# Conv input and PSUM banks in the pixel order row, column, tile instead of tile, row, column

### What does this kernel compute?

```python
xw = x.reshape(B, C, H // 8, 8, W // 8, 8).transpose(0, 2, 4, 1, 3, 5).reshape(-1, C, 8, 8)
qkv = einsum('oi,bihw->bohw', qkv_w, xw) + qkv_b[None, :, None, None]
qkv = conv_general_dilated(qkv, dw_w, (1, 1), padding='SAME', feature_group_count=3 * C, ...) + dw_b
q, k, v = split(qkv, 3, axis=1)                       # each to (tile, 6 heads, 16, 64)
q, k = q / norm(q, axis=-1), k / norm(k, axis=-1)     # over the 64 pixels of a tile
attn_ch = softmax(einsum('bhcn,bhdn->bhcd', q, k) * temperature)
attn_sp = softmax(einsum('bhcn,bhcm->bhnm', q, k) + bias)
out = einsum('bhcn,bhnm->bhcm', einsum('bhcd,bhdn->bhcn', attn_ch, v), attn_sp)
```

### What was edited?

The pixels of `xa`, `xb`, `xr` and the conv banks now stand by row, column, tile: element (row * 8 + column) * 8 + tile. A shift by one column is then a shift by 8 elements inside a row of 64, and the shifted views are runs of 56 or 64 elements. The host hands in `x_pix` in the same order; `x_chan` and the output keep the order by tile. ScalarE's two passes for q and k read the bank in its order and write by tile. `v_sb` stays in the new order, and GpSimd's `double_v` reads it with a step of 8 elements. The `xr` transfers are now one run in each partition.

```diff
+        ROW = WS * NW
+        def by_place(ap):
+            return ap.rearrange("p (n w) -> p n w", w=NW)
+        def placed(ap):
+            return ap.rearrange("p (w n) -> p n w", n=NP)
...
-                nc.scalar.activation(dst[:, u % 2, :], conv_ps[j][0:C, :], ACT.Copy,
+                nc.scalar.activation(placed(dst[:, u % 2, :]), by_place(conv_ps[j][0:C, :]), ACT.Copy,
                                      scale=unscale[0:C, j:j + 1]).then_inc(done[name], 1)
                 after(act, sum_name, u - 1)
-                nc.scalar.activation(qk_sq[:, sq_half, :], conv_ps[j][0:C, :], ACT.Square,
+                nc.scalar.activation(placed(qk_sq[:, sq_half, :]), by_place(conv_ps[j][0:C, :]), ACT.Square,
...
-                v2 = v_sb[2 * PC:C, c % XB, :].rearrange("p (k c) -> p k c", c=WS)
-                p0, dst, src = ((0, slice(1, WS), slice(0, WS - 1)), (2 * PC, slice(0, WS - 1), slice(1, WS)))[i]
+                v2 = v_sb[2 * PC:C, c % XB, :].rearrange("p (r m) -> p r m", m=ROW)
+                left, right = slice(0, ROW - NW), slice(NW, ROW)
+                p0, dst, src = ((0, right, left), (2 * PC, left, right))[i]
...
                 nc.gpsimd.tensor_scalar(v_twice[:, :, :, :],
-                                        per_window(v_sb[:, s % XB, :]).unsqueeze(2).to_broadcast([C, NW, 2, NP]),
+                                        v_sb[:, s % XB, :].rearrange("p (n w) -> p w n", w=NW).unsqueeze(2)
+                                        .to_broadcast([C, NW, 2, NP]),
                                         1.0, 0.0, ALU.mult, ALU.add).then_inc(done["v_twice"], 1)
...
-                        pool.dma_start(per_window(xr[(dy + 1) * E:(dy + 2) * E, side, :])[:, :, r0 * WS:r1 * WS],
-                                     per_window(xa[2 * E:C, side, :])[:, :, (r0 + dy) * WS:(r1 + dy) * WS])\
+                        pool.dma_start(xr[(dy + 1) * E:(dy + 2) * E, side, r0 * ROW:r1 * ROW],
+                                     xa[2 * E:C, side, (r0 + dy) * ROW:(r1 + dy) * ROW])\
...
-                    dst = grid(conv_ps[j][:, :])[:, :, r0:r1, c0:c1]
+                    def grid(ap, dr, dc):
+                        rows = ap.rearrange("p (r m) -> p r m", m=ROW)
+                        return rows[:, r0 + dr:r1 + dr, (c0 + dc) * NW:(c1 + dc) * NW]
+                    dst = grid(conv_ps[j][:, :], 0, 0)
                     def shifted(x):
-                        return grid(x[:, c % 2, :])[:, :, r0 + dy:r1 + dy, c0 + dx:c1 + dx]
+                        return grid(x[:, c % 2, :], dy, dx)
...
-                    dst = per_window(conv_ps[2][0:3 * PC, :])[:, :, r0 * WS:r1 * WS]
+                    dst = conv_ps[2][0:3 * PC, r0 * ROW:r1 * ROW]
...
-    by_pixel = strips.reshape(CORES, -1, C, NQ, 128).transpose(0, 1, 4, 3, 2)
+    by_place = x[0].reshape(C, CORES, H // CORES // WS, WS, Wd // WS // NW, NW, WS)
+    by_place = by_place.transpose(1, 2, 4, 0, 3, 6, 5).reshape(CORES, -1, C, NQ, 128)
+    by_pixel = by_place.transpose(0, 1, 4, 3, 2)
```

More of the change, by code:

```diff
@@ L211, in metaformer_block_kernel @@
         THIRDS = 5
-        def grid(ap):
-            return ap.rearrange("p (w r c) -> p w r c", r=WS, c=WS)
+        ROW = WS * NW
[3 more added lines that the diff above has]
+            return ap.rearrange("p (w n) -> p n w", n=NP)
         def per_window(ap):
@@ L662, in setup_between @@
                     dve.wait_ge(s_mats, 16)
-                    nc.vector.tensor_copy(xr[3 * E:KR, :, :].rearrange("p b (w n) -> p (b w) n", n=NP),
-                                          edge_rows.unsqueeze(1).to_broadcast([KR - 3 * E, 2 * NW, NP]))\
-                      .then_inc(s_edge, 1)
+                    for side in range(2):
+                        last = nc.vector.tensor_copy(by_place(xr[3 * E:KR, side, :]),
+                                                     edge_rows.unsqueeze(2).to_broadcast([KR - 3 * E, NP, NW]))
+                    last.then_inc(s_edge, 1)
                 if b == 1:
@@ L701, in last_of_v @@
                 nc.vector.scalar_tensor_tensor(
-                    v2[:, :, dst], conv_ps[2][p0:p0 + PC, :].rearrange("p (k c) -> p k c", c=WS)[:, :, src],
+                    v2[:, :, dst], conv_ps[2][p0:p0 + PC, :].rearrange("p (r m) -> p r m", m=ROW)[:, :, src],
                     unscale[p0:p0 + PC, 2:3], v2[:, :, dst], ALU.mult, ALU.add).then_inc(done["v2s"], 1)
@@ L1048, in conv2 @@
                     r0, r1 = max(0, -dy), WS - max(0, dy)
-                    dst = per_window(conv_ps[2][0:3 * PC, :])[:, :, r0 * WS:r1 * WS]
+                    dst = conv_ps[2][0:3 * PC, r0 * ROW:r1 * ROW]
                     for w, x in ((conv_a, xa), (conv_b, xb)):
-                        mm(dst, w[:, dy + 1, last_tile],
-                           per_window(x[:, c % 2, :])[:, :, (r0 + dy) * WS:(r1 + dy) * WS],
+                        mm(dst, w[:, dy + 1, last_tile], x[:, c % 2, (r0 + dy) * ROW:(r1 + dy) * ROW],
                            start=(dy == 0 and x is xa), stop=False)
```

### What does the profiler show before the change?

The page is one execution under the profiler, slowest core; times in us unless marked ns, Lnnn a source line. Parts: engine busy times, 40 slices in busy tenths (PEclk is TensorE's granted clock), DMA queues, the critical chain, the costliest instruction groups (busy, mean ns, idle before and its releaser), DMA issues.

```text
span 1398.7 us, 48542 instructions; the slowest of 8 cores (1390.8 to 1398.7 us)
## 1 busy us (share of the span) xinstructions
PE 1289.2 (92%) x16582; PEld 773.0 (55%) x16582; DVE 1213.7 (87%) x3498; ACT 1031.6 (74%) x1925; POOL 607.7 (43%) x1034
## 2 busy tenths in 40 slices
PE   0299999999999999999999999999999999999963
PEld 0046655565555555565556565656555556555541
DVE  1468999999999999999999999999999999999861
ACT  0166787778787877787878787878787878787843
POOL 0344444544454444444544444445444544444311
PEclk9999999999999999999999999999999999999965
DMA  1223333233323332333233323332332333323310
GB/s 57 79 57 87 83 92 86 74 86 93 82 74 87 90 82 76 88 90 85 74 88 90 84 73 90 86 86 75 88 90 78 80 89 90 84 68 78 80 39 18
DMA packets 81672, 110.95 MB, mean 79 GB/s; under 512 B 24401, under 2 KB 47153, under 8 KB 81329
## 3 DMA queue, kind: packets, MB, share of 16 engines
q1 hardware_dynamic: 70722, 96.29, 25.6%
q0 software_dynamic: 10464, 10.98, 3.7%
q10 hardware_dynamic: 240, 0.57, 0.1%
HBM read 27.07 MB, written 12.58 MB: 28 GB/s over the span
## 4 chain that ended last, share of the span: by engine, by line
PE 42%; issue 20%; DVE 20%; ACT 9%; DMA 4%; SPq 2%; DVEq 1%; ACTq 1%; POOL 0%; POOLq 0%
PE conv_ps L1037 8%; PE conv_ps L1038 7%; DMA dw_all<-dw_taps 3%; PE wide_ps L1081 3%; PE conv_ps L1040 3%; PE conv_ps L1051 2%; PE wide_ps L1121 2%; PE conv_ps L1065 2%; PE conv_ps L1149 2%; DVE hb L774 2%; PE wide_ps L1091 2%; SPq L257 2%; PE wide_ps L1141 2%; ACT hq L428 2%; DVE qk_ss L595 2%
## 5 line engine op out<-in xcount | busy, mean ns | idle before, releaser
L1037 PE MATMUL conv_ps<-xa,conv_a 128*128 128x448 f16 (+2 forms) x1152 | 419.6, 364 | 1.6 <-DVE xb L861 1.5
L1038 PE MATMUL conv_ps<-xb,conv_b 128*128 128x448 f16 (+2 forms) x1152 | 418.1, 363 | 0.7 <-issue 0.7
L966 POOL TENSOR_TENSOR o_sb<-x,fb 96x512 f32<-96x512 f32 x64 | 74.0, 1155 | 361.2 <-DVE fb L820 361.2
L1037 PEld LDWEIGHTS conv_ps<-xa,conv_a 128*128 128x128 f16 x1152 | 112.5, 98 | 89.8 <-issue 14.8
L987 POOL DMA_DIRECT2D xa<-xa x64 | 35.3, 552 | 288.2 <-ACT xa L467 288.2
L1038 PEld LDWEIGHTS conv_ps<-xb,conv_b 128*128 128x128 f16 x1152 | 113.4, 98 | 77.1 <-issue 3.3
L354 ACT ACTIVATE p_sp<-wide_ps 128x512 f32<-128x512 f32 x192 | 100.8, 597 | 56.4 <-PE wide_ps L1071 56.4
L428 ACT ACTIVATE hq<-hb 128x1536 fp8e5<-128x1536 f16 x64 | 95.0, 1484 | 64.0 <-DVE hb L774 64.0
L943 POOL TENSOR_SCALAR ln_xn<-xp,ln_r,ln_nb 128x96 f32<-128x96 f32 x256 | 110.9, 444 | 50.9 <-DVE ln_nb L589 50.9
L943 POOL TENSOR_SCALAR ln_xn<-x_pix,ln_r,ln_nb 128x96 f32<-128x96 f32 x256 | 104.9, 422 | 60.5 <-DVE ln_nb L589 60.5
L1065 PE MATMUL conv_ps<-mats,ln_xn 128*96 128x128 f32 x512 | 80.8, 281 | 43.3 <-POOL ln_xn L943 43.3
(11 more groups left out here) (126 smaller groups left out, 3094.9 us busy)
## 6 DMA issues: line engine op xcount, KB each, us to landing
stack<-qk_hi SPq DMA_DIRECT2D x192, 96.0 KB, 2.3
xp<-x_pix SPq DMA_DIRECT2D x64, 192.0 KB, 3.3
stack<-qk_hi SPq DMA_DIRECT2D x192, 64.0 KB, 2.2
xc<-x_chan SPq DMA_DIRECT2D x64, 192.0 KB, 2.5
stack<-qx_lo SPq DMA_DIRECT2D x192, 64.0 KB, 2.0
out<-o_sb SPq DMA_DIRECT2D x64, 192.0 KB, 2.6
stack<-qk_hi SPq DMA_DIRECT2D x192, 32.0 KB, 1.9
stack<-k_lo SPq DMA_DIRECT2D x192, 32.0 KB, 1.9
```

Of the source, the lines that this page charges most:

```text
L1037: mm(dst, conv_a[:, dy + 1, cols(dx)], shifted(xa), start=(k == 0), stop=False)
L1038: mm(dst, conv_b[:, dy + 1, cols(dx)], shifted(xb), start=False, stop=False)
```

### What were the times without the change?

| | |
|---|---|
| time, median of 3 runs | 1398.84 us (1397.48 to 1399.57) |
| the profiled execution | 1400.26 us, span of its slowest core 1398.7 us |
| busy in the span | PE 92%, DVE 87%, ACT 74%, POOL 43% |
| busy in the stretch 600 to 1000 us | PE 396.64, DVE 375.94, ACT 321.00, POOL 188.43 of 400 us |
| granted clock in that stretch | 1.00 |
| ACT copies q_sb and k_sb | 64 each, mean 674 and 684 ns |
| ACT squares qk_sq | 128, mean 676 ns |
| POOL v_twice | 64, mean 1040 ns |
| POOL issue of the xr transfers | 192, mean 566 ns |
| DMA packets | 81672, of them 24401 under 512 B |

### Did it help?

The edit cost 5.7% of the run time.

The changed kernel takes 1473.8 us (median of 4 runs) against 1398.89 us, a ratio of 1.0567 with an interval of 1.049 to 1.0644: about 75 us slower.

A forecast was written before the change was run, and what follows sets the result against it. TensorE and VectorE together were taken to bound the long middle at 20.0 us a unit. From 1398.89 us, only 2 to 3 us in the first units would come off, with no penalty: 1397 us, range 1390 to 1432.

The forecast's parts named there:

- TensorE's gain in its own time: TensorE's 28 shifted matmuls a unit, in runs of 56, each cost some 0.025 us less: 0.7 us a unit, 45 us over 64.
- this gain doesn't reach the end: In the middle VectorE keeps its round of 19.97 us, the period stays near 20 us, and TensorE gets waits in exchange.
- what comes back: Only the first three or four units, where VectorE has less to do, pass on their 0.7 us: 2 to 3 us.
- the xr transfers off the path: The fewer pieces of the xr transfers lie off the path; no size given.
- no penalty: The new steps in ScalarE's writes and GpSimd's v_twice read cost nothing; held a little likelier than the strongest rival.
- the strongest rival: v_twice half as long again, VectorE standing through 0.5 us more in some 60 units: about 1428 us; a little less likely.
- The term that was left out: ScalarE's q, k and square passes, writing 256 bytes apart, may get dearer; about 0.4 us slack ahead of ln_ta, no price.

### Why was the prediction wrong?

**The main cause.** The change made the kernel 75 us slower because it put steps into two access patterns in SBUF, and first of all into the read of GpSimd's v_twice: with a step of 32 bytes from element to element it takes 2092 ns instead of 1040, and in nearly every unit one of VectorE's small operations stands until it ends, while VectorE has no slack. Put into the kernel before by itself, that one access pattern took it from 1399.84 to 1461.34 us. The second is the write of ScalarE's copies and squares of q and k, with a step of 256 bytes. With v_twice in runs and ScalarE's writes still scattered the changed kernel took 1433.15 us, with only ScalarE's passes in runs 1449.73, with both in runs 1387.63. So from 1387.6 us v_twice adds 62.1 us and ScalarE's writes 24.1 us on top of it; in the other order ScalarE adds 45.5 and v_twice 40.7. The price of either depends on the other, 62.1 or 40.7 us for the same v_twice, as each hides some of the other's delay; together they are 86.2 us, against 12.2 us that the rest of the change brings.

**Right: TensorE's gain in its own time.** It was said that a run of 7 costs as much as one of 8, and that runs of 56 take 0.7 us from a unit. The traces agree: pairs of matmuls with 392 columns went from 0.38 to 0.33 us from start to start, those with 448 from 0.43 to 0.38.

**Right: that this gain doesn't reach the end.** The forecast was that VectorE comes round in 19.97 us whatever TensorE does, and that TensorE would only get waits. With both steps taken out the kernel gained 12.2 us, not the 45 of TensorE's shorter matmuls; VectorE's round fell to 19.68 us by its own doing (below), and TensorE waited 11 us in 400 for ScalarE where it had waited for next to nothing.

**Missed, small: what comes back.** The forecast put 2 to 3 us down to the first units, and called the xr transfers off the path. With v_twice and ScalarE's passes in runs 12.2 us came, nearly all by VectorE: the issue of an xr transfer on GpSimd fell from 566 to 497 ns, GpSimd's k_lo behind it began earlier and held VectorE's hb for less time, and hb fell from 532 to 439 ns on average while qx_lo, held by k_lo in four units, rose from 745 to 795 ns, 11.3 us together. What lies off the path as a transfer lay on it as GpSimd's time. That chain is read from the traces and has no run of its own.

**The step that failed: no penalty was taken as the likeliest case.** The forecast of 1397 us put the price of both new steps at nothing, and even its upper end of 1432 us had only a small one; they cost 86.2 us. It named the right mechanism, VectorE's ln_r standing until v_twice ends, as the strongest rival, and then gave the case without penalty a little more weight, on no row at all: no instruction of ScalarE or GpSimd in the kernel before read or wrote with such a step, so nothing spoke for it. A penalty there goes nearly whole into VectorE's time (1.02 us longer cost 0.96 us a unit), so the central figure of the forecast hung on a price that nothing had measured.

**The term that was mis-sized.** The rival priced v_twice at half as long again, 0.5 us a unit and 1428 us. It doubled: 1.05 us longer in the changed kernel, and 1.02 us longer and 61.5 us when put into the kernel before alone. Section 7 of the Trainium skill's page GPSIMD Engine Reference (Performance pitfalls for Q7 kernels) gives 50% more per element for SBUF reads with a step above 8 bytes. The direction agrees; for this instruction, with a step of 32 bytes, the traces show 98 to 101%, and the measurement decides.

**The term that was left out.** ScalarE's scattered writes were named, set against 0.4 us of slack ahead of VectorE's ln_ta, and given no price. They cost 0.46 to 0.50 us for each of four passes a unit, 1.9 us. Two of the four stand ahead of ln_ta, 0.9 us together, and VectorE waits 0.3 us a unit there: the slack took only part of it. But a second way was overlooked: the passes for k stand ahead of the copy u_sb, for which TensorE waits before the biases, 1.1 us a unit, and which in the end makes VectorE wait 0.7 us a unit for the projection. With v_twice in runs that way is open, and ScalarE alone costs 45.5 us, where the first way by itself had been put at some 21 us when the experiments were set up. That second way is read from the waits, and no run cut it alone.

**The hold.** With v_twice's step alone in the kernel before, VectorE's ln_r ends at 719.65 us beside v_twice's 719.63, and the ln_r group takes 922 ns on average instead of 466. In all the traces VectorE's small operations are held beside GpSimd's v_twice and o_sb, and VectorE's hb beside GpSimd's k_lo. Beside GpSimd's ln_xn, whose instructions last 0.4 us, the rows show little of it: VectorE's qk_ta takes 0.24 us there instead of 0.16. In the changed kernel the operation g_ch, with one of its inputs in PSUM, took its usual 0.48 us in the middle of v_twice. The Trainium skill's page GPSIMD Engine Reference, section 8 (Key points), says that GpSimd shares its SBUF interfaces with VectorE and contends with VectorE instructions that have two SBUF inputs or run in a two-port mode. The held operations ln_ta, ln_tb and ln_r have two SBUF inputs and g_ch has one, so the traces agree for them; hb has one tensor as its input, and no trace shows its mode.

### What carries over to other kernels?

Before a layout is changed for one engine, list every access pattern that restores the old one, and look which engine stands on the path while it runs: an instruction of a half idle engine such as GpSimd (43% busy here) can be on the path through the operations of another that it holds. If an order has to be restored while a PSUM bank is copied out by ScalarE, put the step into the PSUM read and write runs: 676 ns with a read step of 32 bytes against 1137 with a write step of 256 bytes here. And where two engines are both without slack, the gain of one is no gain until the other has some.

### What did the runs show of the hardware that was not expected?

- ScalarE, 96x512 fp32 from PSUM to SBUF: 675 ns with a read step of 32 bytes and writes in runs, as with runs on both sides; 1137 to 1186 ns with reads in runs and a write step of 256 bytes. The Trainium skill's page SBUF — State Buffer, under Door 1: The DMA port swizzle, speaks of 16-byte lines in SBUF and a penalty for each access to a new line; the slower writes agree in direction, with a single size of step. The same note says that any non-contiguous access in PSUM slows matmuls down significantly; here a pair of matmuls of 392 columns took 0.38 us in runs of 7, in SBUF and PSUM both, and 0.33 in runs of 56. ScalarE's read of PSUM with a step paid nothing.
- GpSimd's tensor_scalar over 96x1024 fp32 elements takes 1036 to 1040 ns when it reads runs and 2056 to 2092 ns with a step of 32 bytes.
- TensorE took a matmul of 392 columns in runs of 7 in the time of one of 448, and VectorE took 448 elements in 678 ns in runs of 7 and of 56 alike.
